# Ternary-weight sums and squashes at the opening of the attention phase: a new order on TensorE, ScalarE and VectorE

**Trace summary.** One profiled execution on the slowest core, in us unless ns is written; L12 is line 12 of the kernel. 1 busy time (PEld: TensorE's weight loads), 2 busy tenths in 40 slices (PEclk: granted clock), 3 DMA queues, 4 the chain that ended last, 5 costly groups with the idle time before them and its releaser, 6 DMA issues. The chain is left out here.

```text
span 285.3 us, 5406 instructions; the slowest of 8 cores (280.9 to 285.3 us)
## 1 busy us (share of the span) xinstructions
PE 193.4 (68%) x2062; PEld 100.7 (35%) x2062; DVE 225.9 (79%) x365; ACT 183.9 (64%) x252; POOL 181.1 (63%) x327
## 2 busy tenths in 40 slices
PE   0296248454442789768985998649588786979872
PEld 0142126331341234543541654324244333434430
DVE  3699997999698227975989686999478898898883
ACT  2887584070983493988796869268366688487830
POOL 2588997487854008887685897778844756553610
PEclk9998557975755678895996899956979979899997
DMA  6982140000254605370002777100000000001001
GB/s 120 308 318 107 60 165 8 5 0 2 85 215 131 193 0 188 116 287 0 0 0 26 271 237 238 44 0 2 0 2 1 1 0 2 0 0 39 1 37 75
DMA packets 7514, 23.42 MB, mean 82 GB/s; under 512 B 1584, under 2 KB 1584, under 8 KB 6320
## 3 DMA queue, kind: packets, MB, share of 16 engines
q1 hardware_dynamic: 7488, 23.08, 24.5%
HBM read 19.67 MB, written 1.05 MB: 73 GB/s over the span
## 5 line engine op out<-in xcount | busy, mean ns | idle before, releaser
L1898 PE MATMUL ps<-w,wi_hi 128*128 128x512 f16 x128 | 30.8, 395 | 3.5 <-DVE f_vb L2020 1.8
L164 ACT ACTIVATE slot<-slot,w_inv 128x2048 f32<-128x2048 f32 x12 | 23.4, 1993 | 9.1 <-DVE w_inv L160 9.1
L1841 POOL TENSOR_TENSOR f_u3b<-f_vb,wi_hi 128x512 f32<-128x512 f32 x15 | 19.2, 1289 | 14.6 <-ACT f_q3b L1918 9.0
L506 PE MATMUL ps<-w 128*32 128x32 f32 x512 | 13.2, 227 | 19.3 <-DVE w L749 10.5
L1020 PE MATMUL ps<-wi_lo,xT_hi 128*128 128x512 f16 x48 | 21.7, 452 | 0.0
L1019 PE MATMUL ps<-wi_hi,xT_hi 128*128 128x512 f16 x48 | 21.5, 448 | 0.0
L506 PEld LDWEIGHTS ps<-w 128*32 128x32 f32 x512 | 12.3, 139 | 23.6 <-issue 14.5
L1898 PEld LDWEIGHTS ps<-w,wi_hi 128*128 128x128 f16 x128 | 12.5, 101 | 20.2 <-DVE f_vb L2020 2.8
L1351 DVE TENSOR_REDUCE mneg<-ps 128x4 f16<-128x1024 f32 x16 | 18.8, 1213 | 0.2 <-PE ps L1080 0.2
L1246 ACT ACTIVATE PT<-ps 128x1024 f32<-128x1024 f32 x16 | 15.5, 1020 | 5.0 <-PE ps L1144 5.0
L142 ACT ACTIVATE w<-slot 128x2048 f16<-128x2048 f32 x8 | 15.2, 1902 | 4.4 <-DMA slot<-L_ffn_w 4.4
(11 more groups left out here) (302 smaller groups left out, 649.6 us busy)
## 6 DMA issues: line engine op xcount, KB each, us to landing
slot<-L_ffn_w SPq DMA_DIRECT2D x12, 1024.0 KB, 7.1
slot<-L_attn_W_in SPq DMA_DIRECT2D x4, 768.0 KB, 11.0
f_re<-w SPq DMA_DIRECT2D x4, 288.0 KB, 2.7
f_im<-w SPq DMA_DIRECT2D x4, 288.0 KB, 3.1
slot<-L_attn_W_out SPq DMA_DIRECT2D x1, 1024.0 KB, 14.7
wi_hi<-L_ffn_g SPq DMA_DIRECT2D x1, 1024.0 KB, 7.2
out<-X SPq DMA_DIRECT2D x4, 256.0 KB, 2.0
small<-s4d_c SPq DMA_DIRECT2D x1, 512.0 KB, 5.7
```

Of the source, the lines that this page charges most:

```text
L164: act.activation(self.piece(i), self.piece(i), ACT.Tanh, scale=self.inv[:, w:w + 1]).then_inc(self.squashed, 1)
L506: ins = pe.matmul(ps[QUADRANT * e:QUADRANT * (e + 1), bank, col + lo:col + NY * NB], r1[:, b, hh].rearrange("p u v -> p (u v)"), src[:, hh ...
L1841: pool.tensor_tensor(u3[:, cols], v[:, cols], g3[:, cols], ALU.mult).then_inc(K["f_u3"], 1)
L1898: ins = pe.matmul(ps[:, 2 * i + j % 2, :], qT[:, t, i, k, :], wT[:, k, 512 * j:512 * j + 512], start=(k == 0), stop=(k == KD - 1))
```

**Timings so far.**

| what | value |
|---|---|
| median of 3 runs | 287.33 us (286.78 to 287.43) |
| the profiled execution's own time | 287.06 us |
| its span on the slowest core (core 3) | 285.3 us |
| spans of the 8 cores | 280.9 to 285.3 us |
| PE busy | 193.4 us, 68% of the span |
| VectorE (DVE) busy | 225.9 us, 79% |
| ScalarE (ACT) busy | 183.9 us, 64% |
| GpSimd (POOL) busy | 181.1 us, 63% |
| TensorE's mean granted clock, core 3 | 0.823 |

**Reference program.**

```python
def _ternary_quant(w):
    s = jnp.mean(jnp.abs(w))
    wq = jnp.round(jnp.tanh(w / (s + EPS))) * jnp.arctanh(s)
    ...
def _linear_bit(x, w, g):
    return jnp.einsum('bsd,od->bso', _act_quant(_rmsnorm(x, g)), _ternary_quant(w))
...
h = _L0_tok_ref(x, ..., 512)                                 # (16, 256, 512)
qkv = jnp.einsum('bsd,df->bsf', layernorm(h) * ln_w + ln_b, W_in)
Q, K = _rope(Q), _rope(K)
probs = jax.nn.softmax(Q @ K.T / sqrt(32))
h = layernorm(h + (probs @ V) @ W_out + h)
h = layernorm(h + linear_bit(silu(linear_bit(h, w1, g1)) * linear_bit(h, w2, g2), w3, g3))
```

**Patch.** In iteration -1 the partition sum of the first matrix moves on TensorE from ahead of the second Q/K projection to behind the fourth. On VectorE its `invert` moves behind the fourth `qk_out`. On ScalarE the four squashes of the first matrix, three of which stood ahead of the iteration, now stand behind `high_again(0)`, between `stack_out(1)` and `stack_out(2)`, and (two) at the iteration's end behind `x_hi`. The four rounds on VectorE move with them: one behind `values_out(0)`, one behind `last_stack_out`, and two at the iteration's end behind `x_lo`.

```diff
 @block.tensor
                         if nxt and j in (3, 5, 7):
                             project_qk(r, j // 2 - 1)
-                        if c == -1 and j == 3:
-                            weights.sum_partitions(pe, 0)
-
...
                     if nxt:
                         project_qk(r, 3)
+                    if c == -1:
+                        weights.sum_partitions(pe, 0)
 @block.scalar
                     if c == -1:
-                        weights.squash(act, 0, 3)
+                        weights.squash(act, 0, 0)
                     if nxt:
                         high(1)
...
                     if nxt:
-                        for i in range(4):
+                        for i in range(2):
+                            stack_out(i)
+                    if c == -1:
+                        weights.squash(act, 0, 1)
+                    if nxt:
+                        for i in range(2, 4):
                             stack_out(i)
...
                     if nn:
                         x_hi(r, c + 2)
+                    if c == -1:
+                        weights.squash(act, 0, 2)
+                        weights.squash(act, 0, 3)
                 x_hi(First(), 0)
                 weights.sum_abs(act, 0, 2)
                 weights.sum_abs(act, 0, 3)
-                for i in range(weights.QUARTERS - 1):
-                    weights.squash(act, 0, i)
                 run(act, it)
 @block.vector
-                        if c < 1 and j == 3:
-                            weights.invert(dve, c + 1)
+                        if c == 0 and j == 3:
+                            weights.invert(dve, 1)
...
                     if nxt:
+                        qk_out(2)
+                        qk_out(3)
                         if c == -1:
-                            weights.round(dve, 0, 0)
-                        qk_out(2)
-                        if c == -1:
-                            weights.round(dve, 0, 1)
-                        qk_out(3)
+                            weights.invert(dve, 0)
                         dve.wait_ge(a_rope[0], 4 * (c + 2))
                         rotate(dve, r, 1, a_rope[1], c + 1)
                     if c == -1:
                         values_out(0)
+                        weights.round(dve, 0, 0)
                         low_parts(dve, c, 1)
-                        weights.round(dve, 0, 2)
-                        weights.round(dve, 0, 3)
...
                     if nxt:
                         values_out(1)
                         last_stack_out()
+                    if c == -1:
+                        weights.round(dve, 0, 1)
                     if nn:
                         x_lo(r, c + 2)
+                    if c == -1:
+                        weights.round(dve, 0, 2)
+                        weights.round(dve, 0, 3)
```

**Estimate beforehand.** The opening was taken as bound by a chain through TensorE, VectorE, GpSimd and ScalarE's casts, then by nearly full ScalarE. 7.1 us added less 4.5 gained makes 2.6 later; with some absorbed, 2.1 us loss: 289.4 us, range 287.2 to 291.2.

**Outcome.** New time over old: 1.020, so slower.

| | before | with the change |
|---|---|---|
| median time | 287.36 us (286.78 to 287.43, 4 runs) | 293.07 us (291.83 to 293.89, 4 runs) |
| ratio | 1 | 1.020, 95% interval 1.0155 to 1.0244 |
| the profiled execution: time, slowest span | 287.06 us, 285.3 us | 291.83 us, 290.0 us |
| spans of the 8 cores | 280.9 to 285.3 us | 284.8 to 290.0 us |

What follows compares the result with a forecast made beforehand.

Steps and rivals of the forecast that it cites:

- The gain at the front: Opening: without TensorE's wait and with a full-clock second projection, the rotation on GpSimd begins about 4.5 us sooner.
- The late maxima: Iteration 0: 7.1 us more ScalarE work behind the casts, less 4.5, starts VectorE's row maxima about 2.5 us later, near 130.4.
- the later loads of the second matrix: Iteration 0: later loads give the second matrix's sums no head start; no separate size given.
- The part I took as absorbed: After the late maxima of iteration 0: some delay may be absorbed later, leaving 2.1 us of loss; no place named.

**Why the direction was right and the size wrong.**

**The main cause.** The kernel became 5.7 us slower because the first matrix's rounds on VectorE, which free the buffer for the second matrix, ended 10.3 us later (128.1 against 117.8 us), while late squashes (the tanh on ScalarE) held VectorE's row maxima. With the second matrix's sums freed from their last two loads, all else as in the change, the kernel took 289.50 us, 2.9 us over its kernel before instead of 5.7. With only the squashes cut to a sixteenth it still took 291.82 us, 5.2 over. With both edits it took 288.32 us, 1.4 over. By the mean of the eight cores' spans, over the executions of each, the kernel before took 282.5 us, the change 288.8, the first edit 285.6, the second 287.8 and both 282.5, so on the mean core both edits take back the whole loss. And with only loads of the second matrix held back, quarters 1 to 3, the kernel before went from 286.89 to 295.44 us. Two delays run side by side into the same point, the sum of the second matrix on TensorE, and most of the loss goes only when both do. What is left of the median with both edits (1.4 us) lies in the distance of the slowest core from the mean, and its cause stays open.

**The gain at the front: right in kind, one term missed.** I expected the rotation on GpSimd to begin 4.5 us sooner once TensorE no longer waits for the sum ahead of the second projection, worked out on core 3, the slowest of the kernel before. Over all cores that projection's copy and the rotation's start came 2.0 us sooner: TensorE had waited 2.63 us on core 3 but 1.4 us as the mean of the cores, and the clock had fallen in that projection on cores 3 and 4 alone, which made it 1.6 us longer there. The other 1.8 us of the gain of 3.8 at the casts I hadn't seen: the rotation on GpSimd took 3.86 instead of 5.67 us on every core, since no round of VectorE ran beside it; short squashes alone, with the rounds in place, left it at 5.7 us. With the sum put back ahead of the second projection the copy came at 103.1 us again, and the rotation stayed short. The Trainium skill says in "GPSIMD Engine Reference", section "Key points", that GpSimd shares its SBUF interfaces with VectorE and contends with some kinds of VectorE's instructions. The 1.96 against 1.15 us of one same instruction agrees that the two contend; no run here tells which kinds do.

**The late maxima: right, in part by luck.** I forecast the first row maximum 2.5 us later, from 7.1 us of ScalarE work behind the casts less 4.5 us of gain at the front. It came 2.8 us later as the mean of the cores, but as 6.6 less 3.8: both terms were too large, and the errors nearly cancel. The gain of 3.8 us itself was made up otherwise than I had it.

**The step that failed: the later loads of the second matrix.** I wrote that they "give its sums no head start", put no price on that, and forecast 2.1 us of loss in the end. The loads did not just lose a lead, they became a wait. On the slowest core ScalarE waited 2.11 and 0.43 us for the loads ahead of the last two sums, the inverse of the second matrix's mean came 4.1 us later instead of 2.8, and on four of eight cores TensorE's wait (1.99 us on core 0) was followed by a stretch at a mean clock of 0.66, which made the stretch from the fifth to the eighth maximum 6.3 us, against 4.6 on the other four. Together the wait and the clock cost 2.6 us as the mean of the cores, more than the whole forecast. Most of the rows to price it were there (core 3 of the kernel before, TensorE and the loads):

```profile
135.88 0.28 PE L149 MATMUL ps<-w_sums,w_ones 128*128 128x4 f32 x2
```

```profile
slot<-L_ffn_w SPq DMA_DIRECT2D x3, 1024.0 KB, 7.1
```

Before, the four sums ran from 126.85 us without a gap, and a load took a median of 7.1 us from issue to landing. An estimate from these: a last round near 130 us puts the last sum's data near 137, and with the 1.9 us of the sum itself the total near 139 us. TensorE took it at 135.88 us before, and would have asked for it near 138.4 with the maxima 2.5 us late. That gives a wait of about 0.6 us where 1.5 us came, and it says nothing of the clock behind the wait.

**The part I took as absorbed: met, without a reason.** I took 0.4 us off for later slack and named no place for it. From the first exponential (+5.4 us) to the last result (+5.0) 0.4 us was absorbed; where, no run tells. So the trace's sum is 2.8 and 2.6 less 0.4, 5.0 us; the medians differ by 5.7, and the execution traced was the fastest of its four.

**What to carry to other kernels.**

Before an operation that frees a buffer is moved, follow the buffer and not only the engine: issue, landing, first reader, and who waits for that reader. Moving work from a hole in one engine's program to its full stretch can cost nearly its whole length (6.6 of 7.1 us here). Where two delays reach the same instruction, undoing one can show almost nothing (0.1 of 2.0 points here for one, 0.9 for the other) while undoing both shows most (1.4). Price a gain on the mean of the cores: on the slowest core alone a shorter wait and a higher clock look like more than they are (4.5 against 2.0 us here).

**What the runs showed of the hardware.**

One GpSimd multiply of 128x512 elements took 1.15 us alone and 1.96 us with a VectorE round of 128x2048 (1.22 us) beside it; a 128x256 one took 0.73 and 1.71 us. With the change, TensorE's waits of 1.60 to 2.19 us for the second matrix's sums were followed by a stretch with the granted clock partly at 1.2 GHz, on four cores of eight, and those of 0.58 to 1.51 us on the other four were not. A wait can cost nearly as much again (1.7 us here) in the work behind it. Its length alone does not decide: in the kernel before, the clock fell in the projection behind waits of 2.63 and 2.15 us (cores 3 and 4), and not behind one of 2.57 us (core 5). The Trainium skill, "TensorE: Matmul & The Clock Gate", Part 1, tells of a clock that depends on how busy TensorE has been, at 1.2 GHz after idle time; the falls behind waits in these runs agree with that in kind. A 1 MB load issued alone took 4.8 to 5.7 us from issue to landing with the change, and the last of three issued within 5.5 us took 6.5 to 8.1 us. The table load of 1.28 us came right ahead of the first tanh, so it moved with the squash out of a wait into ScalarE's full stretch.
